# Stage joints of a four-layer transformer kernel: another timetable for the low weights and first pieces, the last FFN product behind the next scores, the context read in place for V

## The diff under test

The half chunks of the low weights get another order over the slots of the first batch, with second tables for work at the end of a slot. The last FFN product of a layer (`c_slot_pe(..., 2, "tail")`) is done inside slot 0 of the next layer, behind its scores. `b_v_pe` reads the context where it lies, and the batches of stage B are written out instead of looped. Inside joints, the reciprocal of the first cross-attention pair, a weight split on GpSimd, an FFN product and the V copy on ScalarE change places with their neighbours.

```diff
-LOW_HI = ({0: (0, 1), 1: (2, 3), 2: (4, 5), 4: (6, 7)}, {1: (4,), 2: (5,), 3: (6,), 4: (7,)})
-LOW_LO = ({1: (0, 1), 2: (2, 3), 3: (4, 5), 5: (6, 7)}, {0: (2, 3), 2: (4,), 3: (5,), 4: (6,), 5: (7,)})
+LOW_HI = ({0: (0, 1), 5: (6, 7)}, {4: (6, 7)})
+LOW_HI_END = ({1: (2, 3), 3: (4, 5)}, {1: (4, 5)})
+LOW_LO = ({2: (2,), 4: (4,)}, {0: (2,), 2: (4,)})
+LOW_LO_END = ({0: (0, 1), 2: (3,), 4: (5,), 5: (6, 7)}, {0: (3,), 2: (5,), 4: (6,), 5: (7,)})
...
     # a_slot_pe
+            if c1:
+                c_slot_pe(pe, c1, 2, "tail")
...
+                if p == 4 and mode == "first":
+                    pe.wait_ge(w_lo, a.l * PER_LAYER + NA_HIGH + 4)
...
             if b0:
-                pe.wait_ge(ctx_b, b0.contexts + 1)
-                b_v_pe(pe, 0, b0.vuses + B_V_OF[0])
+                b_v_pe(pe, 0, b0.vuses + B_V_OF[0], 0)
...
     # a_slot_act, ahead of the Q and K copies (and LOW_HI_END at the slot's end)
+            if mode == "first":
+                for i in LOW_HI[a.l > 0].get(s, ()):
+                    low_hi(act, a.l, i)
...
     # a_slot_dve
             if b0:
-                if a.l == 0:
-                    dve.wait_ge(setup_g, 5)
-                context_to_fixed(dve, 0, a_sc, a.heads)
                 b_top_dve(dve, b0, 0)
             if at(1):
                 lo(0)
+            if b0:
+                b_inverse_dve(dve, b0, 0)
...
     # a_slot_pool, at the slot's end
+            if mode == "first":
+                for i in LOW_LO_END[l > 0].get(s, ()):
+                    low_lo(pool, l, i)
...
-        def b_v_pe(pe, i, use):
+        def b_v_pe(pe, i, use, b):
+            ch, cl = (t[:, :, b * KP:b * KP + KC] for t in (cTh, cTl))
...
-            mm3(pe, vb[0:KC, 0:256], (cbh[:, 0, 0:KC], cbl[:, 0, 0:KC]), cols(W1, w, w + 256), True, False)
+            mm3(pe, vb[0:KC, 0:256], (ch[:, 0, :], cl[:, 0, :]), cols(W1, w, w + 256), True, False)
...
     # b_slot_dve
-            if p == 7 and mode != "last":
-                context_to_fixed(dve, b + 1, v_free, a.vuses + B_VUSES + GIVEN)
...
     # b_slot_pool
-            if new and p in (0, 4):
+            if new and p in (1, 4):
                 split_half(pool, W0, b * CH, l * PER_LAYER + b + NA_HIGH + NA_LOW + NB, p // 4)
...
     # c_slot_pe
             if b0:
                 b_out_pe(pe, b0, m, "tail")
-                b_proj_pe(pe, b0, m, "tail")
             if projects and m > 0:
                 project()
+            if b0:
+                b_proj_pe(pe, b0, m, "tail")
...
+        def b_batches(eng, l, slot, begin):
+
+            for b in range(B):
+                a = At(eng, l, b, 1)
+                for p in range(0 if b else begin, NPAIR):
+                    slot(a, p, "first" if b == 0 else "last" if b == B - 1 else "steady", b)
...
     # TensorE's program
-                need = {2: 1, 3: 2, 5: 3, 6: 4}
+                need = {2: 1, 3: 2, 5: 3}
...
-                    a_slot_pe(pe, a, s, mode)
+                    a_slot_pe(pe, a, s, mode, None, At(pe, l - 1, B, 2) if l and s == 0 and mode == "first" else None)
...
                 c_slot_pe(pe, a, 0, "tail")
+                if l + 1 < L:
+                    a_qk_pe(pe, 0, a.uses + 1, a.lns + 1)
                 c_slot_pe(pe, a, 1, "tail")
                 if l + 1 < L:
-                    a_qk_pe(pe, 0, a.uses + 1, a.lns + 1)
-                c_slot_pe(pe, a, 2, "tail")
-                if l + 1 < L:
                     a_v_pe(pe, A_V[7], a.vuses, a.lns + 1)
+                else:
+                    c_slot_pe(pe, a, 2, "tail")
...
     # ScalarE's program
                     a_qk_act(act, 0, a.uses + 1)
+                    a_v_act(act, A_V[7], a.vuses)
                     act.wait_ge(c_f2, a.pairs - 4)
                     low_hi(act, l + 1, 2)
                     low_hi(act, l + 1, 3)
-                    a_v_act(act, A_V[7], a.vuses)
```

More of the change, by code:

```diff
@@ L458, in a_v_dve, with a_slot_pe @@
             dve.tensor_tensor(lo, src, f(hi), ALU.subtract).then_inc(v_free, 1)
-        def a_slot_pe(pe, a, s, mode, b0=None):
+        def a_slot_pe(pe, a, s, mode, b0=None, c1=None):
             new, old = mode != "tail", (lambda k: s - k >= 0 or mode != "first")
@@ L617, in a_slot_act @@
             if mode == "first":
-                for i in LOW_HI[a.l > 0].get(s, ()):
+                for i in LOW_HI_END[a.l > 0].get(s, ()):
                     low_hi(act, a.l, i)
@@ L793, in b_qk_dve @@
             last.then_inc(pj_free, 1)
-        def b_v_pe(pe, i, use):
+        def b_v_pe(pe, i, use, b):
+            ch, cl = (t[:, :, b * KP:b * KP + KC] for t in (cTh, cTl))
             pe.wait_ge(v_free, use - 1 + GIVEN)
             w = BV + i * 512
-            mm3(pe, vb[0:KC, 0:256], (cbh[:, 0, 0:KC], cbl[:, 0, 0:KC]), cols(W1, w, w + 256), True, False)
-            last = mm2_rest(pe, vb[0:KC, 0:256], (cbh[:, 1, 0:KC], None), cols(W1, w + 256, w + 512), True,
+            mm3(pe, vb[0:KC, 0:256], (ch[:, 0, :], cl[:, 0, :]), cols(W1, w, w + 256), True, False)
+            last = mm2_rest(pe, vb[0:KC, 0:256], (ch[:, 1, :], None), cols(W1, w + 256, w + 512), True,
                             "stationary")
@@ L891, in b_slot_pe @@
             if p % 2 == 0:
-                if p == 0:
-                    pe.wait_ge(ctx_b, a.contexts + 1)
-                b_v_pe(pe, p // 2, a.vuses + B_V_OF[p // 2])
+                b_v_pe(pe, p // 2, a.vuses + B_V_OF[p // 2], b)
             if p == 5:
@@ L948, in b_slot_act, with b_inverse_dve @@
                 b_v_act(act, p // 2, a.vuses + B_V_OF[p // 2])
+        def b_inverse_dve(dve, a, p):
+            n = p % 2
+            dve.wait_ge(b_ex, a.pairs + p + 1)
+            dve.reciprocal(rsum[:, n, :], psums[:, n, :]).then_inc(b_rc, 1)
         def b_top_dve(dve, a, p):
@@ L959, in b_slot_dve @@
             m = p % 2
[L960 to L963, removed]
+            if old(1) and (new or p - 1 < 0) and not (mode == "first" and p == 1):
+                b_inverse_dve(dve, a, p - 1)
             if new and p % 2 == 1:
@@ L1311, in slot @@
                     if k == 0:
-                        pe.wait_ge(ctx_b, t + L * B + 1)
+                        pe.wait_ge(ctx_b, t + 1)
                     if old(2):
@@ L1549, in _ @@
                 a_slot_pe(pe, a, 1, "tail")
-                batches(pe, 1, l, lambda a, p, mode, b: b_slot_pe(pe, a, p, mode, b), 2)
+                b_batches(pe, l, lambda a, p, mode, b: b_slot_pe(pe, a, p, mode, b), 2)
                 a, c0 = At(pe, l, B, 1), At(pe, l, 0, 2)
@@ L1599, in _ @@
                 a_slot_act(act, a, 0, "tail", b0)
-                batches(act, 1, l, lambda a, p, mode, b: b_slot_act(act, a, p, mode), 1)
+                b_batches(act, l, lambda a, p, mode, b: b_slot_act(act, a, p, mode), 1)
                 a, c0 = At(act, l, B, 1), At(act, l, 0, 2)
@@ L1649, in _ @@
                 a_slot_dve(dve, a, 2, "tail", B)
-                batches(dve, 1, l, lambda a, p, mode, b: b_slot_dve(dve, a, p, mode, b), 3)
+                b_batches(dve, l, lambda a, p, mode, b: b_slot_dve(dve, a, p, mode, b), 3)
                 a, c0 = At(dve, l, B, 1), At(dve, l, 0, 2)
@@ L1696, in _ @@
                 a_slot_pool(pool, a, 0, "tail", B, l)
-                batches(pool, 1, l, lambda a, p, mode, b: b_slot_pool(pool, a, p, mode, b, l))
+                b_batches(pool, l, lambda a, p, mode, b: b_slot_pool(pool, a, p, mode, b, l), 0)
                 a, c0 = At(pool, l, B, 1), At(pool, l, 0, 2)
```

## The program it belongs to

```python
for i in range(4):
    h = ln(x, ln1_g[i], ln1_b[i])
    q, k, v = split(h @ w_qkv[i], 3)                     # 16 heads of 64
    x = mha(q, k, v) @ w_sa_o[i] + b_sa_o[i] + x
    h = ln(x, ln2_g[i], ln2_b[i])
    k, v = split(context @ w_kv[i], 2)
    x = mha(h @ w_q[i], k, v) @ w_ca_o[i] + b_ca_o[i] + x
    h = ln(x, ln3_g[i], ln3_b[i])
    x = gelu(h @ w_ff1[i] + b_ff1[i]) @ w_ff2[i] + b_ff2[i] + x
# then one cross-attention block with its own weights, residual and layer norm
```

## Baseline

| what | value |
|---|---|
| median of 3 executions | 3388.92 us (3388.75 to 3392.22) |
| the profiled execution: its time, its span | 3389.77 us, 3388.0 us |
| TensorE busy | 3191.1 us, 94% |
| TensorE weight loads busy | 3022.3 us, 89% |
| VectorE, ScalarE, GpSimd busy | 78%, 72%, 65% |
| chain that ended last | TensorE 65%, VectorE 13%, issue 9%, ScalarE 9%, GpSimd 3% |

### One profiled run, no edit

One profiled execution on the slowest core, in us unless ns is written; L12 is line 12 of the kernel. 1 busy time (PEld: TensorE's weight loads), 2 busy tenths in 40 slices (PEclk: granted clock), 3 DMA queues, 4 the chain that ended last, 5 costly groups with the idle time before them and its releaser, 6 DMA issues.

```text
span 3388.0 us, 86282 instructions
## 1 busy us (share of the span) xinstructions
PE 3191.1 (94%) x26600; PEld 3022.3 (89%) x26600; DVE 2651.6 (78%) x6602; ACT 2450.0 (72%) x8339; POOL 2193.6 (65%) x2718
## 2 busy tenths in 40 slices
PE   7999999998999999999999999999899999999898
PEld 6888889988888889998888889999888889998876
DVE  6887889865788879875787878986688877986677
ACT  6777788845777778863777778873677777883455
POOL 6776767765767767765776767776667766776211
PEclk9999999999999999999999999999999999999999
DMA  3000000000000000000000000000100000000200
GB/s 100 13 6 12 13 14 19 13 7 24 20 12 11 8 14 19 18 8 18 26 6 12 12 7 19 19 13 0 37 13 12 7 13 14 19 13 13 70 13 13
DMA packets 20689, 59.40 MB, mean 18 GB/s; under 512 B 3120, under 2 KB 7216, under 8 KB 20528
## 3 DMA queue, kind: packets, MB, share of 16 engines
q1 hardware_dynamic: 18656, 55.75, 5.0%
q10 hardware_dynamic: 1872, 1.62, 0.2%
HBM read 55.26 MB, written 2.10 MB: 17 GB/s over the span
## 4 chain that ended last, share of the span: by engine, by line
PE 65%; DVE 13%; issue 9%; ACT 9%; POOL 3%; DMA 1%; DVEq 0%; ACTq 0%; POOLq 0%; SPq 0%
PE sc L510 7%; PE pj L235 5%; PE pt L493 5%; PE pj L236 5%; PE pj L237 5%; PE pv L483 3%; PE pv L235 3%; PE pv L236 3%; PE pv L237 3%; PE sc L235 3%; PE po L235 3%; PE pv L484 3%; PE po L236 2%; PE po L237 2%; PE sc L237 2%
## 5 line engine op out<-in xcount | busy, mean ns | idle before, releaser
L720 POOL TENSOR_TENSOR prob<-prob,rsum 128x512 f32<-128x512 f32 x512 | 535.5, 1046 | 414.7 <-DVE rsum L633 414.6
L576 ACT ACTIVATE prob<-sc,nmax 128x256 f32<-128x256 f32 x1024 | 477.4, 476 | 220.5 <-DVE nmax L628 220.3
L637 DVE TENSOR_TENSOR ptl<-pt,pth 128x512 fp32r<-128x512 f32 x512 | 352.7, 689 | 151.8 <-ACT pth L562 143.8
L628 DVE TENSOR_REDUCE nmax<-sc 128x2 f32<-128x512 f32 x512 | 351.0, 686 | 69.0 <-PE sc L510 60.7
L709 POOL TENSOR_TENSOR otl<-otr,oth 128x256 fp32r<-128x256 f32 x512 | 377.0, 736 | 40.2
L562 ACT ACTIVATE pth<-pt 128x512 fp32r<-128x512 f32 x512 | 306.3, 598 | 89.9 <-PE pt L493 83.1
L483 PE MATMUL pv<-pth,vhl 128*128 128x256 f32 x1024 | 303.4, 318 | 69.9 <-DVE otr L647 51.9
L1013 POOL TENSOR_TENSOR prob<-prob,rsum 128x308 f32<-128x308 f32 x256 | 179.0, 700 | 276.6 <-DVE rsum L963 276.2
L704 POOL TENSOR_TENSOR oth<-otr,ones 128x256 fp32r<-128x256 f32 x512 | 313.9, 613 | 54.5 <-DVE otr L647 52.1
L910 ACT ACTIVATE prob<-sc,nmax 128x77 f32<-128x77 f32 x1024 | 318.3, 323 | 17.4 <-DVE nmax L953 11.3
L235 PE MATMUL pj<-hTh,w0h 128*128 128x256 f32 x1024 | 317.7, 310 | 6.2 <-DVE hTl L343 3.4
(11 more groups left out here) (246 smaller groups left out, 12887.8 us busy)
## 6 DMA issues: line engine op xcount, KB each, us to landing
staged<-in_wts SPq DMA_DIRECT2D x83, 512.0 KB, 3.7
landed<-in_wts SPq DMA_DIRECT2D x11, 512.0 KB, 6.6
out_y<-otr SPq DMA_DIRECT2D x8, 256.0 KB, 2.1
xres<-in_x SPq DMA_DIRECT2D x1, 1792.0 KB, 12.7
brow<-in_rows ACTq DMA_DIRECT2D x4, 384.0 KB, 3.5
prob<-in_wts SPq DMA_DIRECT2D x2, 512.0 KB, 3.8
prob<-in_ctx_t SPq DMA_DIRECT2D x1, 312.0 KB, 5.9
brow<-in_ctx_t SPq DMA_DIRECT2D x1, 312.0 KB, 6.3
```

The costliest lines, as they stand in the source:

```text
L576: last = act.activation(prob[:, j, q * S:(q + 1) * S], sc[j][:, q * S:(q + 1) * S], ACT.Exp, bias=nmax[:, j, q:q + 1], accum_out=psums[:, ...
L628: dve.tensor_reduce(nmax[:, j, 0:2], sc[j][:, :].rearrange("p (q k) -> p q k", q=2), AX.X, ALU.max, negate=True).then_inc(a_mx, 1)
L637: dve.tensor_tensor(ptl[:, j, :], pt[j][:, :], f(pth[:, j, :]), ALU.subtract).then_inc(a_pl, 1)
L720: pool.tensor_tensor(v, v, rsum[:, j, 0:2].unsqueeze(2).to_broadcast([P, 2, S]), ALU.mult).then_inc(a_nm, 1)
```

## Timing with the edit

The kernel needs nearly the same time, 0.39% less.

The changed kernel takes 3376.88 us (median of 5 executions, 3375.86 to 3380.08) against 3392.19 us of the kernel before in the same series: a ratio of 0.9961, 95% interval 0.995 to 0.9973. By that ratio it is faster by 0.39%, about 13 us, half of the 26 us forecast; the two medians lie 15 us apart, the two profiled spans 12.8. The profiled execution took 3377.01 us, its span 3375.2 us.

A forecast was written before the change was run, and what follows sets the result against it. TensorE, busy for 94% of the span, was taken as the bound, so only its idle time or slow clock counts. Gains of 14, 10, 3 and 1 to 2 us made about 28, cut to 26: 3363 us, between 3347 and 3385.

The forecast's parts named there:

- The term: Joint into cross-attention: moving the weight split, reciprocal and copies away from the first normalised scores gains 4 times about 2.5 us, 10.
- This step: First self-attention batch, layers 2 to 4: the new timetable removes ScalarE's wait for the last low chunk, about 14 us gained.
- the way to end slower: First layer: second and third chunks finish behind output work, 5.5 us each; with slow joints about 3400 us; chance of slower 0.08.
- The FFN product ahead of the last cross-attention projection: Joint into the FFN: about 0.7 us of product goes ahead of the 1.84 us wait, 4 times, 3 us gained.
- the first joint of a layer: Value copy leaves the 4.70 us DMA wait, but the first exponential still stands behind it; 1 to 2 us gained in all.
- Written-out batches and the dropped copies: Cross-attention in steady running: TensorE has no idle time, so unrolling and dropping two context copies per batch give nothing by themselves.

## Review

### Why the prediction was right in direction and wrong in size

The kernel became 0.39% faster, about 13 us, where 26 us were forecast. Two large effects of opposite sign make up that number, and the forecast had one of them too small and the other with the wrong sign.

**The main cause of the gain: one weight split on GpSimd that no longer stands ahead of the first cross-attention scores.** Put back alone in the changed kernel, it makes it 22 us slower (3398.7 us); moved alone in the kernel before, it makes that 21 to 22 us faster (3368.4 us, ratio 0.9934). The four joints into cross-attention took 335.6 us before and 311.1 after. The mechanism was forecast as it is: TensorE waited 2.02 us for scores behind the split, and ran at a slow clock afterwards. The term was mis-sized: 10 us were counted, 24.5 came, 20.1 of them by the split alone and 4.4 by the removed copies and the earlier reciprocal. Layer 1, whose joint kept the full clock before (1.00), gained 3.4 us; layers 2 to 4, at 0.89, 0.83 and 0.77 of full clock in the 30 us behind the joint, gained 6.0, 7.0 and 8.2. Four times 3.4 is 13.5; the other 11 go with the clock. The forecast had 2.02 us of wait and 3.4 us of lost clock from layer 2, 5.4 in all, and that layer did gain 6.0; but it counted 2.5 us for a joint, without a reason, and did not look at layers 3 and 4, where the slow clock lasts longer: about 10 and 14 us, against 7 in layer 2.

In these traces the clock has two levels. In the kernel before, cut into 2 us, it is 0.50 behind the wait of layer 2 and 1.00 from 1238 us on (stretch, length, busy us and instructions by engine, granted clock, DMA share, GB/s):

```profile
1232.00:1234.00 2.00, 2.00 (x11) 2.00 (x11) 0.67 (x1) 0.38 (x2) 0.13 (x1) 0.50 0.00 0
...
1238.00:1240.00 2.00, 2.00 (x20) 1.95 (x18) 0.94 (x3) 0.94 (x4) 0.00 (x0) 1.00 0.00 0
```

Behind the wait the kernel before starts a 256-column matmul every 0.21 us:

```profile
1231.55 0.41 PE L237 MATMUL pj<-hTh,w1l 128*128 128x256 f32 x1
1231.76 0.41 PE L235 MATMUL pj<-hTh,w1h 128*128 128x256 f32 x1
```

and the changed kernel, in the same place, every 0.12 us:

```profile
1232.87 0.29 PE L239 MATMUL pj<-hTh,w1l 128*128 128x256 f32 x1
1232.99 0.28 PE L237 MATMUL pj<-hTh,w1h 128*128 128x256 f32 x1
```

These are 1.2 and 2.4 GHz; a mean of 0.83 is time at either level, not a level between. The Trainium skill, "TensorE: Matmul & The Clock Gate", Part 1, says the same, that the gate passes half of the pulses or all; the trace agrees, 0.21 against 0.12 us.

**The main cause of the loss: the new timetable of the low half chunks.** The forecast said that the wait of ScalarE for the last low chunk "should go: 3 times 4 to 5 us, about 14". This step failed. The 4.04 us wait did go, but the first batches of layers 2 to 4, with the joints ahead of them, became 5.3 us longer. With the old tables in the otherwise changed kernel they are 10.6 us shorter than with the new ones, layer 1 is 12 us shorter, and the whole kernel takes 3352.5 us, 24 us less. In that kernel ScalarE still waits for the chunk, but 2.4 to 2.6 us where it was 2.9 to 4.0, and TensorE behind it 1.0 to 1.2 us where it was 1.6 to 2.7: part of the wait goes without the timetable. The clock behind it still fell, to 0.83 in two of the three layers. Two things stand behind the loss:

- In all four layers the last low half was moved to the end of slot 5. The landing tile comes free later, the next chunk lands later, and GpSimd, whose program has that chunk's split ahead of the low half of hT (the transposed input of the next projection), waits up to 2.8 us for it; TensorE waits up to 4.08 us for that half, and the clock of the 20 us around it is 0.83 in layer 2. With the low half of hT written first, the kernel is 9.4 us faster; in layers 2 to 4 the first batches are 7.6 us shorter, in layer 1 nothing is gained. The forecast asked whether the chunk would be ready for its reader, and not when its tile would be free for the next one.
- In layer 1 the second halves of two chunks were put behind the attention output of slots 2 and 4, while TensorE asks for them at the start of slots 3 and 5. It waits 4.91 and 4.05 us. With these two halves in the middle of their slots the kernel is 9.6 us faster. This was named as the way to end slower, at 5.5 us each, so 11; the measured loss of the start and first batch is 9.0 us. It should have stood in the sum, since both orders can be read in the code.

These two account for 7.6 of the 10.6 us and for 9.1 of the 12; what makes the rest, some 3 us in each, stays open.

**The smaller terms.** The FFN product ahead of the last cross-attention projection was forecast at 0.7 us a layer, 3 in all, and the joints gave 4.4: 0.7 in each of layers 2 to 4, as counted, and 2.2 in layer 1, where the clock in the 4 us behind the 1.84 us wait had been 0.50 and 0.65 and is now 1.00. At the first joint of a layer 1 to 2 us were counted, as the first exponential would still stand behind the DMA wait; so it does, and TensorE's waits for the value copy and the first normalised scores fell from 16.3 to 14.5 us. With the old timetable, joints and first batches of layers 2 to 4 are 5.3 us shorter than before, which leaves that much to the V copy, the FFN product and the other edits there. They were not tried apart. Written-out batches and the dropped copies were counted as nothing in steady running, and that holds: a cross-attention batch takes 31.74 us before and after.

The sum, stretch by stretch: -24.5 and -4.4 at the joints, +9.0 and +5.3 in the first batches, +1.5 in the last block, which varies by as much among kernels that share its code; with 0.4 in the rest this is -12.8, the difference of the two spans.

### What to carry to other kernels

Where one landing tile serves a chain of chunks, moving a split later also moves every later chunk; follow the chain to the first reader that has to wait, and look at what stands behind that wait in the same engine's order. A short wait at a stage joint is priced with the clock behind it: read the granted clock over the whole stretch until it is full again, and in every layer, since taking away the same 2.02 us wait by that one move gave 2.2 us in one layer and 7.1 in another. When a change bundles several moves, take the two that act at different joints apart: here one alone was worth more than all together.

### What the runs showed of the hardware that was not expected

The same wait of 2.02 us, at the same place in four layers, was followed by three different losses of clock and once by none (0.89, 0.83, 0.77 and 1.00 in the 30 us behind it, in one execution of the kernel before). With the split alone put back into the changed kernel, the same wait was followed by 0.89 in all four layers. What decides between these no run here shows.

Writing out 24 loop iterations raised what the instruction queues fetched, by section 3 of the page from, before,

```profile
q8 instruction: 87, 1.43, 0.2%
```

to, after,

```profile
q8 instruction: 131, 2.15, 0.3%
```

(packets, MB, share of 16 engines) and cost or gave nothing: 31.74 us per batch in either form. The Trainium skill, "Runtime: NRT & Kernel Launch", section "Instruction fetch mechanics", says that a taken branch to a place outside the fetched pages stalls and that this is one reason why kernels prefer to be unrolled. In this stage, where TensorE is busy for 126.4 of the 127 us from 520 to 647 before, the loop shows no such stall.
